# Moving the node blocks' normalisation from VectorE to ScalarE, column by column, and four block steps from layer two to layer one

## The diff under test

The centred copy (qxc) of a block is gone. VectorE makes only the sum and the negative mean of a block. ScalarE then squares (x - mean) in 16 instructions, one for each of the 16 rows of a partition, with the mean as bias and the sum of squares accumulated by the same instruction; VectorE no longer reduces the squares. VectorE turns 1/std and the negative mean into a scale and a bias, and ScalarE makes h in 16 Relu instructions. The leaky step reads one operand from PSUM and the other from the copy in SBUF, and TensorE waits for it before it overwrites the bank. ScalarE's and TensorE's parts of a block step are moved to other places among the edges' work. 24 block steps instead of 20 stand in the first stage, so that each group of the second has one. The gathers' semaphores are joined into one ring.

```diff
-Q_EARLY = 20
+Q_EARLY = 24
@@ VectorE
             def q_centre(b)
                 oq.do(v.tensor_reduce(st[:, 0, :], cols(x1), AX.X, ALU.add))
-                oq.do(ts(st[:, 1, :], st[:, 0, :], 1.0 / D, None, ALU.mult))
-                tt(cols(qxc), cols(x1), wide(st[:, 1, :], CB), ALU.subtract).then_inc(T["centered"], 1)
+                ts(st[:, 1, :], st[:, 0, :], -1.0 / D, None, ALU.mult).then_inc(T["centered"], 1)
             def q_variance(b):
                 dve.wait_ge(T["square"], NB + b + 1)
-                oq.do(v.tensor_reduce(st[:, 0, :], cols(qsq), AX.X, ALU.add))
+                after(dve, Q["hn"], b - 1)
                 ts(st[:, 2, :], st[:, 0, :], 1.0 / D, EPS, ALU.mult, ALU.add).then_inc(T["var"], 1)
             def q_h_rows(b):
                 oq.do(v.reciprocal(st[:, 4, :], st[:, 3, :]))
-                after(dve, q_h[b % 2], 16 * (b // 2))
-                after(dve, Q["hturned"], 2 * (b - 1))
-                stt(out=cols(qh[:, b % 2]), in0=cols(qxc), scalar=0.0, in1=wide(st[:, 4, :], CB),
-                    op0=ALU.max, op1=ALU.mult).then_inc(Q["hn"], 1)
+                tt(st[:, 2, :], st[:, 1, :], st[:, 4, :], ALU.mult).then_inc(Q["scaled"], 1)
             def q_result(b):
                 dve.wait_ge(Q["os"], 2 * (b + 1))
-                oq.do(leaky(qlk[:, b % 2], qlk[:, b % 2]))
+                link(leaky_of(qlk[:, b % 2], bank(4, 2), qlk[:, b % 2]), Q["lk"], b + 1)
             def step_q(k):
+                if 1 <= k <= NB:
+                    q_variance(k - 1)
                 if k < NB:
                     q_x1(k)
                 if 1 <= k <= NB:
-                    q_variance(k - 1)
                     q_h_rows(k - 1)
@@ ScalarE
             def q_square(b):
                 act.wait_ge(T["centered"], NB + b + 1)
-                activation(qsq, qxc, ACT.Square).then_inc(T["square"], 1)
+                for c in range(CB):
+                    ins = activation(cols(qsq)[:, c, :], cols(qx[:, b % QX])[:, c, :], ACT.Square, bias=st[:, 1, c:c + 1],
+                                     accum_out=st[:, 0, c:c + 1])
+                ins.then_inc(T["square"], 1)
+
+            def q_h_rows(b):
+                st = q_stat[:, b % 2]
+                act.wait_ge(Q["scaled"], b + 1)
+                after(act, q_h[b % 2], 16 * (b // 2))
+                after(act, Q["hturned"], 2 * (b - 1))
+                for c in range(CB):
+                    ins = activation(cols(qh[:, b % 2])[:, c, :], cols(qx[:, b % QX])[:, c, :], ACT.Relu,
+                                     bias=st[:, 2, c:c + 1], scale=st[:, 4, c:c + 1])
+                ins.then_inc(Q["hn"], 1)
@@ ScalarE, layer one
                 if g + 1 < GE:
                     e_mat(g + 1)
+                for k in beside_e(g - 1) if g else ():
+                    turned_and_products(k)
+                    squares(k)
+                if g + 1 < GE:
                     e_square(g + 1)
-                for k in beside_e(g):
-                    step_q(k)
                 e_turned(g, 0)
                 e_turned(g, 1)
+                for k in beside_e(g):
+                    block_root(k)
                 e_hidden(g, 0)
                 e_hidden(g, 1)
                 for k in beside_e(g):
-                    if k < NB:
-                        q_square(k)
+                    block_rows(k)
@@ ScalarE, the sums' stage
             for g in range(GE):
+                if g > 0:
+                    d_root(g - 1)
+                    for k in beside_d(g - 1):
+                        squares(k)
                 if g + 1 < GE:
                     d_mat(g + 1)
                     d_rows(g + 1)
                 ...
                 for k in beside_d(g):
-                    step_q(k)
-                    if k < NB:
-                        q_square(k)
-                act.wait_ge(S["var"], GE + g + 1)
-                activation(st[:, 3, :], st[:, 2, :], ACT.Sqrt).then_inc(S["std"], 1)
+                    block_root(k)
+                    if 0 <= k - 2 < NB:
+                        for n in (2 * k - 4, 2 * k - 3):
+                            q_h_turned(n)
+                    block_rows(k)
+                    if 0 <= k - 2 < NB:
+                        for n in (2 * k - 4, 2 * k - 3):
+                            q_o_rows(n)
@@ TensorE
             def q_residual(n):
-                after(pe, Q["os"], n - 1)
+                after(pe, Q["lk"], n // 2)
             ...
             for g in range(GE):
-                for k in beside_e(g):
-                    step_q(k)
                 pe.wait_ge(S["a"], g + 1)
                 ...
                 e_output(g, 1)
+                for k in beside_e(g):
+                    step_q(k)
```

More of the change, by code:

```diff
@@ L255, in build @@
         qx = part(work, Z0 + 2 * BW, [QX, BW])
-        qxc = part(work, Z0 + (2 + QX) * BW, [BW])
         qsq = part(work, Z0 + (3 + QX) * BW, [BW])
@@ L340, in build @@
         t_in, t_out = ring("t_x_loaded", 3), ring("t_rows_stored")
-        Q = sems("q", "turned at h relu u g1 added x1 hn hturned ht o os out")
+        Q = sems("q", "turned at h relu u g1 added x1 hn scaled hturned ht o os lk out")
         q_in, q_g1, q_h, q_out = ring("q_loaded", 3), ring("q_g1_stored"), ring("q_h_stored"), ring("q_out_stored")
-        own_got, own_kept = ring("own_x_here", OWN), ring("own_x_stored", OWN)
+        got, own_kept = ring("rows_gathered", NBR), ring("own_x_stored", OWN)
+        OWN_ALL = [16 * GT * len(range(k, GE, OWN)) if k < OWN else 0 for k in range(NBR)]
+        NEAR_ALL = [OWN_ALL[k] + 16 * GT * len(range(k, GE, NBR)) for k in range(NBR)]
+        SUM2_ALL = [NEAR_ALL[k] + 16 * GT * len(range(k, GE, SUM2)) for k in range(SUM2)]
         placed = sem("places_sent")
-        near_got = ring("near_here", NBR)
         S = sems("e", "centered square var std self mat d1 run place a turned at h relu u g1")
@@ L348, in build @@
         zeroed, counted, sort = sem("slots_zeroed"), sem("relations_counted"), sem("sort_steps")
-        sum2_got = ring("sum2_here", SUM2)
         G = sems("d", "d1 mat run x1 h")
@@ L353, in build @@
         fix = sems("fix", "ve act pe sent")
-        nbr_got = ring("neighbour_here", 3)
         C = sems("perm", "mat hs run hf")
@@ L386, in all_landed, with own_here, near_here, sum2_here @@
                 eng.wait_ge(signal, counts[q] if isinstance(counts, list) else counts)
+        def own_here(eng, g):
+            eng.wait_ge(got[g % OWN], 16 * GT * (g // OWN + 1))
+        def near_here(eng, g):
+            eng.wait_ge(got[g % NBR], OWN_ALL[g % NBR] + 16 * GT * (g // NBR + 1))
+        def sum2_here(eng, g):
+            eng.wait_ge(got[g % SUM2], NEAR_ALL[g % SUM2] + 16 * GT * (g // SUM2 + 1))
+        def neighbours_here(eng, s):
+            eng.wait_ge(got[s % 3], SUM2_ALL[s % 3] + 16 * GT * (s // 3 + 1))
         def nodes_done(eng):
@@ L613, in q_h_rows, with leaky_of @@
                 oq.do(v.reciprocal(st[:, 4, :], st[:, 3, :]))
-                after(dve, q_h[b % 2], 16 * (b // 2))
-                after(dve, Q["hturned"], 2 * (b - 1))
-                stt(out=cols(qh[:, b % 2]), in0=cols(qxc), scalar=0.0, in1=wide(st[:, 4, :], CB),
-                    op0=ALU.max, op1=ALU.mult).then_inc(Q["hn"], 1)
+                tt(st[:, 2, :], st[:, 1, :], st[:, 4, :], ALU.mult).then_inc(Q["scaled"], 1)
             def leaky(to, of):
                 return stt(out=to, in0=of, scalar=0.01, in1=of, op0=ALU.mult, op1=ALU.max)
+            def leaky_of(to, made, copied):
+                return stt(out=to, in0=made, scalar=0.01, in1=copied, op0=ALU.mult, op1=ALU.max)
             def q_result(b):
                 dve.wait_ge(Q["os"], 2 * (b + 1))
-                oq.do(leaky(qlk[:, b % 2], qlk[:, b % 2]))
+                link(leaky_of(qlk[:, b % 2], bank(4, 2), qlk[:, b % 2]), Q["lk"], b + 1)
                 after(dve, q_out[b % 2], 16 * (b // 2))
@@ L688, in step_e @@
                 v.tensor_copy(by_feature(ed1[:, q])[:, :, 0], by_feature(erun[:, 1 - q])[:, :, GT]).then_inc(S["d1"], 1)
-                dve.wait_ge(near_got[g % NBR], 16 * GT * (g // NBR + 1))
+                near_here(dve, g)
                 rows = near[g % NBR]
@@ L1170, in keep_own @@
             def keep_own(g):
-                sp.wait_ge(own_got[g % OWN], 16 * GT * (g // OWN + 1))
+                own_here(sp, g)
                 load(edge_group(xd_t, g), own[:, g % OWN], own_kept[g % OWN])
@@ L1358, in _ @@
                     t = g * GT + k
-                    gather_slowly(own[:, g % OWN, k * D:(k + 1) * D], x, dsafe[:, t:t + 1], own_got[g % OWN])
+                    gather_slowly(own[:, g % OWN, k * D:(k + 1) * D], x, dsafe[:, t:t + 1], got[g % OWN])
             all_landed(pool, t_out, ROWS_STORED)
             pool.wait_ge(T["flat"], NB)
+            all_landed(pool, got, OWN_ALL)
             gather(last_row[:], node_rows, last_i[:, 0:1], placed)
@@ L1372, in _ @@
                     t = g * GT + k
```

(46 more changed lines are left out.)

## The program it belongs to

```python
h = jnp.maximum(_layernorm(x, axis=-1), 0.0)          # _layernorm: (x - m) / sqrt(var + 1e-5)
x = x + _L0_gnn_ref(h, edge_index, W1, b1, W2, b2)     # layer one
h = jnp.maximum(_layernorm(x, axis=-1), 0.0)
x = x + _L1_gnn_ref(h, edge_attr_64, src, dst, edge_type_32, relation_weight, res_w1, res_w2)
# for a node without incoming edges h_nb = 0, so that layer two is
#   x + leaky_relu(h @ res_w1.T, 0.01)
```

## The kernel as it stood

| | us |
|---|---|
| median of 3 runs | 4185.53 |
| lowest, highest | 4181.41, 4191.09 |
| the profiled execution | 4179.29 |
| its span | 4177.6 |
| VectorE (DVE) busy | 2722.9 (65%) |
| GpSimd (POOL) busy | 2853.9 (68%) |
| TensorE (PE) busy | 1938.3 (46%) |
| ScalarE (ACT) busy | 1412.6 (34%) |

### Its profile

How to read it: one execution, slowest core, us unless ns; L and a number is a source line. 1 busy time by engine, 2 the same in 40 slices (tenths; PEclk the granted TensorE clock), 3 DMA queues, 4 the chain that set the end, 5 groups by cost and what they waited for, 6 DMA issues and landing times.

```text
span 4177.6 us, 40688 instructions
## 1 busy us (share of the span) xinstructions
PE 1938.3 (46%) x10767; PEld 1515.5 (36%) x10767; DVE 2722.9 (65%) x5251; ACT 1412.6 (34%) x2876; POOL 2853.9 (68%) x4049
## 2 busy tenths in 40 slices
PE   6729995566665122222110002552454565766663
PEld 2216664444444121121100002441433453665553
DVE  9947765788886799999952332592676556444442
ACT  0018873333332222222210001301202122887773
POOL 8878866888885878666147776666666610678777
PEclk9969996555555555555555555755757577666665
DMA  6668874444444455555432223523424332222210
GB/s 236 238 234 263 263 248 134 127 141 144 149 147 127 132 171 178 178 174 168 136 83 77 71 72 110 147 56 100 141 65 144 99 97 76 60 60 59 58 53 28
DMA packets 261687, 547.80 MB, mean 131 GB/s; under 512 B 107793, under 2 KB 119931, under 8 KB 261463
## 3 DMA queue, kind: packets, MB, share of 16 engines
q1 hardware_dynamic: 179702, 445.68, 32.7%
q0 software_dynamic: 81760, 99.52, 9.9%
HBM read 275.18 MB, written 273.83 MB: 131 GB/s over the span
## 4 chain that ended last, share of the span: by engine, by line
POOL 51%; issue 20%; DVE 14%; PE 8%; ACT 4%; DMA 3%; POOLq 0%; SPq 0%; DVEq 0%; ACTq 0%
POOL arena L1337 17%; POOL work L1337 14%; POOL result L1332 8%; POOL slot_rows L1332 8%; POOL pause L1345 3%; PE banks L1788 2%; DMA work<-slot_rows 2%; DVE arena L816 1%; DVE arena L824 1%; PE banks L1889 1%; PE banks L1969 1%; DVE arena L620 1%; DVE work L626 1%; ACT work L1695 1%; ACT work L1704 1%
## 5 line engine op out<-in xcount | busy, mean ns | idle before, releaser
L1332 POOL DMA_INDIRECT result<-work,outi x392 | 474.5, 1210 | 304.8 <-DVE work L1039 183.9
L1332 POOL DMA_INDIRECT slot_rows<-work,dsafe x392 | 397.1, 1013 | 282.1 <-POOL pause L1350 185.3
L1337 POOL DMA_INDIRECT arena<-g_by_node_and_edge,m_idx x392 | 437.9, 1117 | 184.1 <-POOL pause L1345 105.2
L1337 POOL DMA_INDIRECT work<-in_x,dsafe x392 | 437.7, 1117 | 112.7 <-POOL pause L1345 104.9
L1337 POOL DMA_INDIRECT arena<-h_by_node_and_edge,m_idx x392 | 405.1, 1034 | 111.6 <-POOL pause L1345 60.0
L1780 PE MATMUL banks<-ident,work 128*128 128x128 f32 x392 | 100.8, 408 | 718.3 <-ACT arena L1489 645.2
L1337 POOL DMA_INDIRECT arena<-input_and_place_by_node,src_i x252 | 311.9, 1238 | 74.6 <-POOL pause L1345 73.7
L1780 PEld LDWEIGHTS banks<-ident,work 128*128 128x128 f32 x392 | 68.9, 213 | 742.0 <-issue 661.4
L1875 PE MATMUL banks<-ident,work 128*128 128x128 f32 x556 | 117.9, 351 | 388.2 <-DMA work<-slot_rows 279.3
L1875 PEld LDWEIGHTS banks<-ident,work 128*128 128x128 f32 x556 | 81.8, 179 | 411.2 <-DMA work<-slot_rows 231.4
L877 DVE TENSOR_TENSOR work<-work,ends 128x896 f32<-128x896 f32 x28 | 46.7, 1668 | 274.4 <-DMA work<-h_by_node_and_edge 245.8
(11 more groups left out here) (338 smaller groups left out, 6560.9 us busy)
## 6 DMA issues: line engine op xcount, KB each, us to landing
slot_rows<-work SPq DMA_DIRECT2D x64, 834.0 KB
work<-slot_rows SPq DMA_DIRECT2D x139, 384.0 KB, 3.4
input_and_place_by_node<-arena SPq DMA_DIRECT2D x49, 528.0 KB, 3.0
g_by_node_and_edge<-arena SPq DMA_DIRECT2D x49, 512.0 KB, 6.0
arena<-x_of_destination SPq DMA_DIRECT2D x56, 448.0 KB, 4.3
work<-g_by_node_and_edge SPq DMA_DIRECT2D x49, 512.0 KB, 4.3
h_by_node_and_edge<-work SPq DMA_DIRECT2D x49, 512.0 KB, 6.6
work<-h_by_node_and_edge SPq DMA_DIRECT2D x56, 448.0 KB, 4.3
```

The lines of the kernel that those rows point to most:

```text
L1332: pool.indirect_dma_start(out=table[:, :], out_offset=bass.IndirectOffsetOnAxis(ap=idx, axis=0), in_=of, in_offset=None, bounds_check=boun ...
L1337: pool.indirect_dma_start(out=to, out_offset=None, in_=table[:, :], in_offset=bass.IndirectOffsetOnAxis(ap=idx, axis=0)).then_inc(signal, 16)
```

## Measured

Faster: a run takes 3.4% less time than it did.

The changed kernel takes 4041.35 us (median of 8 runs, 4029.05 to 4053.91) against 4183.64 us (8 runs, 4177.53 to 4191.09): ratio 0.966, 95% interval 0.964 to 0.968. That is 142 us less. The forecast was 4080 us, with a range of 4040 to 4150 us: the measured time lies inside it, 1.35 us from its fast end.

The account below looks back on a forecast made before the run. VectorE was taken to bound the sums' stage, and gathers, with VectorE in block groups, to pace layer one's, where ScalarE could become the limit. 4185 - 125 + 20 gave about 4080 us, range 4040 to 4150 us.

Parts of the forecast that it names:

- What bounded the kernel where the change acts: Sums' stage: VectorE, busy for 675 of 746 us, sets the pace; GpSimd is busy for 453 us.
- The sum of the sums' stage: Sums' stage: four times 14 and some 24 times 3.3 us, less a little for pressing gathers, about -125 us.
- four double groups: Sums' stage: the four groups with two block steps, 39.56 against 25.75 us, go, saving 14 us each.
- the price of a block's passes: Sums' stage, VectorE: three wide passes of 3.6 us together go per block, one small product of about 0.2 us comes.
- The gathers' limit: Sums' stage: gathers need an estimated 21 us a group, slightly below the about 22 us a group should then need.
- ScalarE as the new limit of layer one's stage: Layer one's stage: ScalarE can become the limit, near 25 us a block group against 23 to 24; +20 us booked.
- The way to a slower kernel: Column instructions take 0.5 us each: layer one +150 us, half the sums' gain kept, near 4255 us; slower: chance 0.07.

## Looking back

### Why the kernel became faster, and where the forecast was off

The forecast was 4080 us, 105 us less than the 4185 us of the kernel before: 125 us won in the stage of the sums and 20 us lost in layer one's stage. Measured were 4041 us, 142 us less. By the traces 166 us were won and 21 lost. The 4041 us are inside the stated range of 4040 to 4150 us, but only just.

**What bounded the kernel where the change acts: right.** The forecast took VectorE as the limit of the stage of the sums, where it was busy for 675 of 746 us. That stage gave the whole gain: from its first scan to its last it took 738.5 us before and 572.3 us after, 166 us less. GpSimd, the other candidate, waited 70.9 us in this stage of the old kernel for rows to be freed, so it could have gone faster.

**The main cause, measured in steps.** Three things add up to the 142 us. Raising only the number of early block steps from 20 to 24, so that no group of the sums has two, took the old kernel from 4185 to 4142 us (43 us). Making a block's variance and its root earlier in VectorE's and ScalarE's order, with every wide pass where it was, took it on to 4093 us (49 us); 35 us of that are in the sums' stage and 7 us in layer one's groups, and in both a wait of VectorE for the root went away. The rest, 52 us by the two medians, came with everything else that the change does, above all the transfer of the squares and of h to ScalarE; no run took it apart. By the traces it shortens the sums' stage by a further 82.6 us (654.9 to 572.3) and costs 26 us ahead of it. In the middle of that stage a group with one block needs 25.5 us before, 24.3 us with the order alone and 20.7 us after, and VectorE's work in it is 23.7, 23.6 and 20.1 us: the last step is the 3.5 us of passes that VectorE no longer makes.

**The sum of the sums' stage: right in kind, too small.** The forecast took 56 us for four double groups and 3.3 us in some 24 others for three wide passes less a small product, held 10 us back, and booked 125 us. Measured were 166.2: 48.2 us from the even spread, 35.4 us from the order and 82.6 us from the rest. The term that was missing is the 35 us of the wait for the block's root: before, VectorE made the variance and needed the root at once, while ScalarE was still at its copies, and sat 1.2 us in each group (5.9 us in five). With the order alone changed this wait vanished with no pass removed. The row of that wait stood in the trace of the kernel before; the forecast priced busy time only. Two smaller terms were off as well. The double groups gave 48 instead of 56 us: only three of them, at 14 us, lie between the first and the last scan, and the rest comes from shorter groups at the end. And the price of a block's passes was right (3.3 us forecast, 3.6 us less work measured), but it was counted for 24 groups, while the four double ones lose those passes too, which makes 13 us.

**The gathers' limit: reached, about as the forecast had it.** The forecast held 10 us back because the gathers, estimated at 21 us a group, might press. (The 0.27 us between two gathers in its estimate is in the trace, though not in the rows that were shown.) The changed kernel's 392 gathers of this stage started from 1363.6 us to 1952.5 us, 21.0 us a group, GpSimd never waited in them for rows to be freed, and the last scan started 5.5 us behind the last gather, where it had been 97 us behind in the old kernel and 83 us with the order alone. ScalarE waited 126.3 us for gathered rows, 22 times. In its order the block's root stands behind the copy of these rows, so that VectorE waited too, 17.3 us in seven waits, 13.6 us of it in the first three. The groups of the middle took 20.7 us, the average one 21.2 us. VectorE and the gathers now keep nearly the same pace. With 1.08 us more work for VectorE in each group the kernel took 23.5 us more, and the gathers' own busy time rose by 24.4 us (431.1 to 455.5 us), still without a wait for free rows; so that run can't say which of the two would be left as the limit if the other were faster.

**ScalarE as the new limit of layer one's stage: right, and its price too, but for a mixed reason.** The forecast put a block group there at 25 us and booked 20 us. In the changed kernel five successive groups with a block took 25.4 us each (1047.60 to 1174.47 us), and this is what VectorE waited for in them (us, times, longest):

```profile
DVE q_stat L618 <- ACT work L1519: 19.2, 5, 4.0
DVE estat L679 <- ACT estat L1599: 6.1, 5, 1.3
DVE q_stat L623 <- ACT q_stat L1512: 1.5, 5, 0.3
```

All of it is ScalarE. Over a similar stretch of the old kernel (1051.47 to 1188.25 us, six groups of 22.8 us) most waits were for gathers:

```profile
DVE arena L691 <- DMA work<-input_and_place_by_node,src_i: 10.2, 2, 5.2
DVE arena L691 <- DMA arena<-input_and_place_by_node,src_i: 5.3, 1, 5.3
DVE q_stat L613 <- ACT q_stat L1500: 1.1, 4, 0.3
```

The groups themselves cost only 6.6 us more in all, since the gathers had held the old kernel to nearly the same pace: over the whole walk VectorE waited 88.7 us for gathered rows before and 33.5 us after, and 105 us for ScalarE where it had been 5. The other 14.4 us are in the handover to the sums' stage, which the forecast did not name: ScalarE and TensorE have the last block's rows, copies and squares ahead of the correction for which the next stage's gathers wait. With no block beside the last group the handover shrank by 10.4 us and the kernel took 4029.5 us. The total of 21 us met the 20 us that were booked, but by luck: they were booked for the groups, and two thirds of it fell on the handover.

**The way to a slower kernel: did not happen.** It needed 0.5 us for a column instruction. A run of 16 took 5.3 to 5.4 us, 0.33 to 0.34 us each, with or without accumulation. (Its own time, 4255 us, does not follow from its terms either: 4185 us, 150 us more in layer one's stage and half of the 125 us won make about 4272 us.) The Trainium skill, in "ScalarE: Activation LUTs" under "What ACT_TABLE_LOAD costs", gives such an instruction 186 ns, 0.833 ns for each element of a partition and about 93 ns for each pointer operand, and lets neighbours overlap by 93 ns. By that a square with a pointer bias is 332 ns and a relu with pointer bias and scale 425 ns, estimates from that page; the trace agrees, with 337 and 428 ns. With the overlap the relu should follow its neighbour by 332 ns, and it does (0.33 to 0.34 us); the square should follow by 239 ns, and the trace has 0.33 us, with the read of the accumulator (191 ns) between.

**What stays open.** With the early variance 6.8 us were won in layer one's groups; the vanished wait for the root there, 6.2 us, fits, but that trace also had a higher granted TensorE clock in this stretch (0.64 of full speed against 0.56, and 0.53 in the changed kernel), and for the same reason the 26 us that the rest of the change costs ahead of the sums may be too high. Of the 14.4 us of the handover 4 us are unexplained. Why the gathers become longer when VectorE has more work was not tested. The columns were not tried in the sums' stage alone with the wide passes kept in layer one, which by the traces might keep most of the gain without the loss.

### What to carry to other kernels

Price a step off the limiting engine by its passes and by the waits that stand between them: a short instruction on another engine, asked for too late in a fixed order, was worth as much here (49 us) as three wide passes a block moved away (52 us net). Try the order first: here it moved no work to another engine. Before work is moved to an idle engine, look at each stage for itself and at the last round of each: the same move won 83 us where VectorE set the pace and lost 26 us ahead of it, where gathers did, part of it only because the last round's moved work stood ahead of what the next stage waited for. Look also at how far a supplier is ahead of its user at the end of a stage: the gathers' lead fell from 97 to 5.5 us, so that the next change has to reckon with both engines. And a test that adds work to one engine tells the limit only if the other engines' instructions keep their length.

### What the runs showed of the hardware

A column square with accumulation is two instructions in the trace, one of 337 ns and a read of the accumulator of 191 ns, and yet the pair comes every 0.33 us, no slower than the relu without accumulation but with a second pointer operand (428 ns, every 0.33 to 0.34 us). One wide square of 1024 elements took 1.06 us on ScalarE before; the same square in 16 columns takes 5.3 us, and the mean's subtraction and the reduction come with it.

VectorE's leaky step took 1.22 us with both operands in SBUF and 1.22 us with one of them in PSUM.

A gather's length depended on what ran beside it. Of 392 in the stage of the sums the middle one took 0.95 us in every kernel, but the 392 were busy for 431.1 us in all in the changed kernel and for 455.5 us when VectorE made one reduction more in each group, with no wait for free rows in either.
